# Float32 probabilities and values in the self attention of an eight-core transformer block, one power for its two norms, and waits ahead of the late GpSimd weight splits

## The edit

The exponentials of self attention are used in float32, with float32 values, in one product for each head; their split into two halves, and that of the values, are gone, and the four exponential tiles have a buffer each. The whole of a batch element's heads is normalised in one event. The layer norm and the RMS norm behind it take one GpSimd power instead of two in a row. The list of events is in another order. One of the second mixture's experts has its split moved from the merged stage to ex1, the three last low pieces of the merged stage are put behind `xr_ready` and `sq2_ready` of b = 1, and those of ex1 behind the choice of experts. GpSimd's clearing of q1 and q2 in ex0 is spread over its splits.

```diff
-M_LOADS = {"ex0": (0, M_STAGED), "at": (M_STAGED, 6), "ex1": (6, E1)}
-M_PIECES = {"at": range(0, 3 * 4), "ex1": range(3 * 4, 3 * E1)}
+M_LOADS = {"ex0": (0, M_STAGED), "at": (M_STAGED, 5), "ex1": (5, E1)}
+M_PIECES = {"at": range(0, 3 * 3), "ex1": range(3 * 3, 3 * E1)}
...
+CHOICE_STEPS = 21
+ARRAYS_AFTER = [13, 17, 21, 25]
...
             def _(pool):
                 for j in range(EARLY.stop, E0 * PIECES):
                     split_low(core, pool, j)
-
-                for q in (core.q1, core.q2):
-                    pool.memset(q[:], 0.0)
+                    if j in ARRAYS_AFTER:
+                        pool.memset((core.q1, core.q2)[ARRAYS_AFTER.index(j) // B][:, ARRAYS_AFTER.index(j) % B, :, :], 0.0)
...
-            (5, 0): [("chT", 0, 0), ("chT", 0, 1)], (5, 1): [("cwo", 0, 0), ("cwo", 0, 1), ("turns", 0, 0)],
-            (5, 2): [("sln1", 0, 0)], (6, 0): [("sln2", 0, 0)], (6, 2): [("sx", 0, 0)], (6, 3): [("cnorm", 1, 0), ("sqk", 0, 0)],
-            (7, 0): [("sturn", 0, 0)], (7, 2): [("shalf", 0, 0)],
-            (7, 3): [("chT", 1, 0), ("sq1T", 0, 0), ("skT", 0, 0), ("sv", 0, 0)],
-            (8, 0): [("smax", 0, 0), ("sq1T", 0, 1), ("skT", 0, 1)],
-            (8, 2): [("sq2T", 0, 0), ("smax", 0, 1), ("sq1T", 0, 2)], (8, 3): [("cnorm", 1, 1)]}
+            (5, 0): [("chT", 0, 0), ("chT", 0, 1)], (5, 1): [("cwo", 0, 0), ("cwo", 0, 1)], (5, 2): [("sln", 0, 0), ("turns", 0, 0)],
+            (6, 1): [("sxr", 0, 0)], (6, 3): [("sx", 0, 0), ("cnorm", 1, 0)], (7, 1): [("sqk", 0, 0)],
+            (7, 3): [("sturn", 0, 0), ("chT", 1, 0)],
+            (8, 2): [("shalf", 0, 0)],
+            (8, 3): [("sq1T", 0, 0), ("skT", 0, 0), ("cnorm", 1, 1), ("smax", 0, 0), ("skT", 0, 1), ("sq1T", 0, 1),
+                     ("chT", 1, 1), ("cwo", 1, 0), ("cwo", 1, 1), ("sln", 1, 0), ("smax", 0, 1), ("sv", 0, 0), ("sq2T", 0, 0),
+                     ("sq1T", 0, 2)]}
...
-    fill = {0: [("chT", 1, 1), ("cwo", 1, 0), ("cwo", 1, 1), ("sln1", 1, 0)], 1: [("sln2", 1, 0)],
-            2: [("sx", 1, 0), ("sout", 0, 0)], 3: [("sqk", 1, 0)]}
+    fill = {0: [("sxr", 1, 0)], 1: [("sx", 1, 0)], 2: [("sqk", 1, 0)]}
     for c in range(H1 // HG):
-        order += first(c - 1, "slow") + first(c, "sst") + first(c + 2, "smax") + first(c + 1, "sq2T") + first(c, "shigh")
-        order += first(c - 1, "spv") + first(c + 3, "sq1T") + fill.get(c, [])
-    order += [("slow", 0, 3), ("sturn", 1, 0), ("spv", 0, 3), ("shalf", 1, 0), ("sout", 0, 1), ("sq1T", 1, 0), ("skT", 1, 0),
-              ("shT", 0, 0), ("smax", 1, 0), ("sv", 1, 0), ("sq1T", 1, 1), ("skT", 1, 1), ("shT", 0, 1), ("smax", 1, 1),
-              ("sq2T", 1, 0), ("sq1T", 1, 2)]
-    fill = {0: [("swo", 0, 0), ("swo", 0, 1)], 1: [("shn", 0, 0)], 2: [("sout", 1, 0), ("srouter", 0, 0)],
-            3: [("shT", 1, 0)], 4: [("sout", 1, 1), ("shT", 1, 1), ("swo", 1, 0), ("swo", 1, 1), ("shn", 1, 0), ("srouter", 1, 0)]}
+        order += first(c, "sst") + first(c + 2, "smax") + first(c + 1, "sq2T") + first(c - 1, "spv") + first(c + 3, "sq1T")
+        order += fill.get(c, [])
+    order += [("sturn", 1, 0), ("spv", 0, 3), ("shalf", 1, 0), ("sout", 0, 0), ("sq1T", 1, 0), ("skT", 1, 0), ("shT", 0, 0),
+              ("smax", 1, 0), ("skT", 1, 1), ("sq1T", 1, 1), ("sv", 1, 0), ("smax", 1, 1), ("sq2T", 1, 0), ("sq1T", 1, 2)]
+    fill = {0: [("swo", 0, 0), ("swo", 0, 1)], 2: [("shn", 0, 0)], 3: [("srouter", 0, 0)],
+            4: [("sout", 1, 0), ("shT", 1, 0), ("swo", 1, 0), ("swo", 1, 1), ("shn", 1, 0), ("srouter", 1, 0)]}
     for c in range(H1 // HG + 1):
-        order += second(c - 1, "slow") + second(c, "sst") + second(c + 2, "smax") + second(c + 1, "sq2T") + second(c, "shigh")
-        order += second(c - 1, "spv") + second(c + 3, "sq1T") + fill.get(c, [])
+        order += second(c, "sst") + second(c + 2, "smax") + second(c + 1, "sq2T") + second(c - 1, "spv") + second(c + 3, "sq1T")
+        order += fill.get(c, [])
     return order
...
-M_HIGHS_AFTER = {("cx", 1, 0): 4, ("chigh", 0, 5): 1, ("chigh", 0, 11): 1, ("chigh", 1, 5): 1, ("shigh", 0, 0): 1,
-                 ("shigh", 0, 1): 1, ("shigh", 0, 2): 1, ("shigh", 1, 0): 1, ("shigh", 1, 1): 1}
-M_LOWS_AFTER = {("cq1T", 0, 0): 4, ("clow", 0, 4): 1, ("clow", 0, 10): 1, ("clow", 1, 4): 1, ("sx", 1, 0): 2, ("shn", 0, 0): 3}
+M_HIGHS_AFTER = {("cx", 1, 0): 5, ("chigh", 0, 5): 1, ("chigh", 0, 11): 1, ("sq2T", 0, 1): 1, ("sq2T", 0, 2): 1}
+M_LOWS_AFTER = {("cq1T", 0, 0): 4, ("clow", 0, 4): 1, ("clow", 0, 10): 1, ("sxr", 1, 0): 1, ("sturn", 1, 0): 2}
...
-        kk, sv = st.sb("kk", [S, B, 2, H1 * PAD], F16), st.sb("sv", [S, B, H1, 2 * VW], F16)
+        kk, sv = st.sb("kk", [S, B, 2, H1 * PAD], F16), st.sb("sv", [S, B, H1, VW])
...
-        spT = st.sb("spT", [S, 2, W])
-        sph, spl = (st.sb(n, [S, 2, W], F16) for n in ("sph", "spl"))
+        spT = st.sb("spT", [S, 4, W])
...
-                    if what == "sln1":
-                        pool.wait_ge(s_var, 2 * b + 1)
-                        pool.tensor_tensor(srstd[:, b:b + 1], sve[:, b:b + 1], core.half[0:S, 0:1], ALU.pow).then_inc(s_rstd, 1)
-                    if what == "sln2":
-                        pool.wait_ge(s_var, 2 * b + 2)
-                        pool.tensor_tensor(srms[:, b:b + 1], sms[:, b:b + 1], core.half[0:S, 0:1], ALU.pow).then_inc(s_rstd, 1)
+                    if what == "sln":
+                        pool.wait_ge(s_var, b + 1)
+                        pool.tensor_tensor(spower[:, b, :], spower[:, b, :], core.half[0:S, 0:2], ALU.pow).then_inc(s_power, 1)
+                    if what == "sxr" and b == B - 1:
+                        pool.wait_ge(xr_ready, b + 1)
+                    if what == "sturn" and b == B - 1:
+                        pool.wait_ge(sq2_ready, b + 1)
...
-                    if what == "sln1":
+                    if what == "sln":
 
                         dve.wait_ge(sums_ready, b + 1)
                         dve.bn_aggr(smoments[:, b, :], core.x_sums[:, b, :]).then_inc(s_stats, 1)
-                        dve.wait_ge(s_stats, 3 * b + 1)
-                        dve.tensor_scalar(sve[:, b:b + 1], smoments[:, b, 1:2], LN_EPS, None, ALU.add).then_inc(s_var, 1)
-                    if what == "sln2":
-
-                        dve.wait_ge(s_rstd, 2 * b + 1)
-                        dve.tensor_tensor(sms[:, b:b + 1], smoments[:, b, 1:2], srstd[:, b:b + 1], ALU.mult).then_inc(s_stats, 1)
-                        dve.wait_ge(s_stats, 3 * b + 2)
-                        dve.tensor_tensor(sms[:, b:b + 1], sms[:, b:b + 1], srstd[:, b:b + 1], ALU.mult).then_inc(s_stats, 1)
-                        dve.wait_ge(s_stats, 3 * b + 3)
-                        dve.tensor_scalar(sms[:, b:b + 1], sms[:, b:b + 1], RMS_EPS, None, ALU.add).then_inc(s_var, 1)
-                        dve.tensor_scalar(core.base[:, b, :], core.x[:, b, :], smoments[:, b, 0:1], srstd[:, b:b + 1],
+                        dve.wait_ge(s_stats, b + 1)
+                        var = smoments[:, b, 1:2]
+                        dve.tensor_scalar(spower[:, b, 0:1], var, LN_EPS, None, ALU.add)
+                        dve.tensor_scalar(spower[:, b, 1:2], var, 1.0 + RMS_EPS, LN_EPS * RMS_EPS, ALU.mult, ALU.add)\
+                           .then_inc(s_var, 1)
+                    if what == "sxr":
+
+                        dve.wait_ge(s_power, b + 1)
+                        dve.tensor_scalar(xn[:, b, :], core.x[:, b, :], smoments[:, b, 0:1], spower[:, b, 1:2],
+                                          ALU.subtract, ALU.mult).then_inc(xr_ready, 1)
+                        dve.tensor_scalar(core.base[:, b, :], core.x[:, b, :], smoments[:, b, 0:1], spower[:, b, 0:1],
                                           ALU.subtract, ALU.mult).then_inc(n_ready, 1)
-                    if what == "sx":
-                        dve.wait_ge(s_rstd, 2 * b + 2)
-                        dve.wait_ge(n_ready, b + 1)
-                        dve.tensor_scalar(xn[:, b, :], core.base[:, b, :], srms[:, b:b + 1], None, ALU.mult).then_inc(xr_ready, 1)
...
-                    if what == "sv":
-                        n = at("sv", b)
-                        dve.wait_ge(v_hi, n)
-                        dve.tensor_tensor(sv[:, b, :, VW:VW + HD1], by_head(bank_of("sv", b)[0:S, 0:D]), sv[:, b, :, 0:HD1],
-                                          ALU.subtract).then_inc(v_lo, 1)
...
-                    if what == "slow":
-
-                        n = at("slow", b, j)
-                        dve.wait_ge(sph_ready, n)
-                        after(dve, spv_written, n - 2)
-                        dve.tensor_tensor(spl[:, n % 2, :], spT[:, n % 2, :], sph[:, n % 2, :], ALU.subtract).then_inc(spl_ready, 1)
                     if what == "sout":
 
-                        n, hs = at("sout", b, j), slice(j * H1 // 2, (j + 1) * H1 // 2)
-                        o = bank_of("spv", b, 2 * j)[0:S, 0:H1 // 2 * 2 * VW].rearrange("p (h d) -> p h d", d=2 * VW)
```

(80 more changed lines are left out.)

## The program it belongs to

```python
x = x + jnp.tanh(g_xattn[1]) * _L1_xattn_ref(_layernorm(x, axis=-1), ctx_768, ctx_768, ...)
x = x + jnp.tanh(g_ffn[1]) * _L1_ffn_ref(_layernorm(x, axis=-1), ...)
# _L1_ffn_ref(x):
def attention(x, wq, wk, wv, wo, freqs_cis):          # 16 heads of 16
    q = apply_rope((x @ wq).reshape(B, S, NH, HD), freqs_cis)
    k = apply_rope((x @ wk).reshape(B, S, NH, HD), freqs_cis)
    v = (x @ wv).reshape(B, S, NH, HD)
    scores = jnp.einsum('bqhd,bkhd->bhqk', q, k) / np.sqrt(HD)
    attn = jax.nn.softmax(jnp.where(causal[None, None], scores, NEG), axis=-1)
    return jnp.einsum('bhqk,bkhd->bqhd', attn, v).reshape(B, S, H) @ wo
h = x + attention(rmsnorm(x, attn_norm_w), wq, wk, wv, wo, freqs_cis)
out = h + moe_ffn(rmsnorm(h, ffn_norm_w), router_w, w1, w2, w3)     # 8 experts, 2 of them for each token
```

## Where the time went without the edit

| what | value |
|---|---|
| time before, median of 3 | 413.63 us (413.29 to 427.57) |
| profiled execution, its own time | 413.06 us |
| span of the slowest core in it | 411.2 us (cores 408.3 to 411.2) |
| busy TensorE / VectorE / ScalarE / GpSimd | 80% / 59% / 49% / 40% |
| self attention and the end of cross attention | about 266 to 341 us of the span |
| 284 to 297 us: TensorE busy, VectorE busy | 5.70, 10.81 us |
| 297 to 305 us: TensorE busy, granted clock | 7.59 us, 0.50 |
| 318 to 326 us: TensorE busy, VectorE busy | 1.45, 7.49 us |
| 326 to 340 us: TensorE busy, granted clock | 9.02 us, 0.50 |
| 340 to 360 us: TensorE busy, granted clock | 14.77 us, 0.76 |
| 360 to 411 us: TensorE busy, granted clock | 47.95 us, 1.00 |

### Profiler output for the unedited kernel

How to read it: one execution, slowest core, us unless ns; L and a number is a source line. 1 busy time by engine, 2 the same in 40 slices (tenths; PEclk the granted TensorE clock), 3 DMA queues, 4 the chain that set the end, 5 groups by cost and what they waited for, 6 DMA issues and landing times. The chain is left out here.

```text
span 411.2 us, 7681 instructions; the slowest of 8 cores (408.3 to 411.2 us)
## 1 busy us (share of the span) xinstructions
PE 329.6 (80%) x2827; PEld 263.5 (64%) x2827; DVE 243.4 (59%) x535; ACT 202.3 (49%) x462; POOL 166.0 (40%) x101
## 2 busy tenths in 40 slices
PE   0989885892999999999994789667378358699996
PEld 0544663752989898988882467446336337599996
DVE  3487755448636352524413689655855735888963
ACT  2376652222566565656633678626435214546531
POOL 2000142100966564656890768532500502454600
PEclk9999999565799999999997599969858656899999
DMA  5599301940259999999962140400040220044000
GB/s 144 167 338 289 113 2 10 291 166 1 101 132 272 272 301 279 296 315 298 296 227 71 34 155 2 153 2 2 4 150 2 77 76 2 0 155 155 2 2 22
DMA packets 37036, 55.25 MB, mean 134 GB/s; under 512 B 2666, under 2 KB 27656, under 8 KB 36872
## 3 DMA queue, kind: packets, MB, share of 16 engines
q1 hardware_dynamic: 36472, 54.53, 44.3%
q10 hardware_dynamic: 528, 0.24, 0.2%
HBM read 53.38 MB, written 0.23 MB: 130 GB/s over the span
## 5 line engine op out<-in xcount | busy, mean ns | idle before, releaser
L775 POOL TENSOR_TENSOR w_first<-w_staged,w_first 128x1024 f16<-128x1024 f32 x32 | 70.2, 2215 | 65.9 <-ACT w_first L766 65.9
L1363 POOL TENSOR_TENSOR m_split<-w_staged,m_split 128x1024 f16<-128x1024 f32 x24 | 51.7, 2166 | 29.3 <-ACT m_split L1356 29.2
L1293 PE MATMUL ex_yb<-w_second,ex_h 128*128 128x256 f32 x256 | 59.2, 384 | 0.3 <-DVE ex_yf L1184 0.2
L1293 PEld LDWEIGHTS ex_yb<-w_second,ex_h 128*128 128x128 f32 x256 | 47.4, 190 | 6.3 <-issue 0.5
L1281 PE MATMUL ex_hid<-ex_xT,w_first 128*128 128x128 f16 x768 | 48.0, 225 | 1.2 <-ACT ex_xT L1225 0.8
L1281 PEld LDWEIGHTS ex_hid<-ex_xT,w_first 128*128 128x128 f16 x768 | 45.4, 101 | 4.0 <-issue 3.3
L1238 ACT ACTIVATE ex_h<-ex_hid,b 128x128 f32<-128x128 f32 x128 | 36.2, 370 | 13.9 <-PE ex_hid L1281 13.9
L1189 DVE SCALAR_TENSOR_TENSOR ex_y<-ex_yf,ex_slot_gate,ex_y 128x256 f16<-128x256 f32 x16 | 28.6, 1788 | 9.3 <-ACT ex_y L1252 9.3
L2138 PE MATMUL ex_z<-hT,m_split 128*128 128x224 f16 x192 | 25.4, 271 | 3.8 <-DVE ex_p L2064 3.8
L766 DVE CAST w_first<-w_staged 128x1024 f16<-128x1024 f32 x15 | 12.6, 843 | 24.5 <-DMA w_staged<-in_w 24.5
L2069 DVE TENSOR_TENSOR ex_split<-ex_p,ex_split 128x224 f16<-128x224 f32 x32 | 26.7, 834 | 0.2 <-ACT ex_split L2111 0.2
(11 more groups left out here) (353 smaller groups left out, 691.9 us busy)
## 6 DMA issues: line engine op xcount, KB each, us to landing
w_staged<-in_w SPq DMA_DIRECT2D x16, 1024.0 KB, 15.9
w_second<-in_w SPq DMA_DIRECT2D x16, 1024.0 KB, 14.4
w_staged<-in_m_w SPq DMA_DIRECT2D x24, 512.0 KB, 6.0
b<-in_b SPq DMA_DIRECT2D x1, 2048.0 KB, 11.5
xa_wl<-in_w0l SPq DMA_DIRECT2D x1, 768.0 KB, 13.0
k<-khi SPq DMA_DIRECT2D x16, 46.9 KB, 6.4
ctx<-in_ctx SPq DMA_DIRECT2D x2, 281.2 KB
rows<-in_rows SPq DMA_DIRECT2D x1, 544.5 KB, 17.4
```

Of the source, the lines that this page charges most:

```text
L775: eng.tensor_tensor(core.w_first[:, e % RING, 1, at], core.w_staged[:, e % STAGES, at], core.w_first[:, e % RING, 0, at], ALU.subtract).th ...
L1293: last = pe.matmul(yb[0:SLOTS, 0:D], h[:, e % 2, f, :], core.w_second[:, e % RING, f * D:(f + 1) * D], start=(f == 0), stop=(f == FC - 1))
L1363: eng.tensor_tensor(core.m_split[e][:, 1, n, :], core.m_staged[:, e % M_STAGED, n, :], core.m_split[e][:, 0, n, :], ALU.subtract).then_inc ...
```

## A guess before measuring

VectorE, not TensorE, was taken to set the pace where the change acts. Gains summed to 18 us; 1 us for weight loads and 1 us for ex1 against, 1 us for clock: 413.6 - 17 = 396.5 us, range 389 to 404 us.

## Timing with the edit

Faster: a run takes 5.4% less time than it did.

The changed kernel takes 391.0 us (390.74 to 391.44, 4 runs) against 413.59 us for the kernel before: ratio 0.9457, 95% interval 0.9439 to 0.9476, that is 22.6 us less. The forecast was 396.5 us in a range of 389 to 404 us. The profiled execution took 391.17 us; its slowest core is again core 2, with a span of 389.4 us.

A forecast was written before the change was run, and what follows sets the result against it.

The forecast's parts named there:

- The two holds of 4.5 and 6.0 us: Merged stage: two float32 SBUF operations of VectorE stand still during GpSimd's weight splits; the change removes both stalls, 10.5 us.
- Operations that read PSUM run on beside a piece: Behind the moved splits, the next VectorE operations read PSUM, which kept their usual time beside GpSimd; no separate size.
- Float32 at the end of the last element: Self attention's end: halves and two normalising operations go, about 2 us exposed; float32 products load weights longer, about 1 us against.
- TensorE's clock gives 1 us: TensorE's granted clock of 0.50 behind the stalls may rise and give 1 to 3 us; 1 us taken.
- The earlier output product of cross attention: Cross attention's output product of b = 1 comes earlier, 1.5 us.
- one power for two norms: b = 1's chain loses a power of 0.65 us and three small operations, 1.1 us.
- The wait in ex1: Choice of experts in ex1: the gate takes out two stalls of 1.7 and 1.8 us, 3 us.
- More low halves held in ex1: Three more splits in ex1 can each hold a VectorE low half by 1.4 us; expert 7's pieces just in time; costs 1 us.
- The rival way: Ex1 splits come too late, stalling TensorE; merged stage only trades waits: about 423 us; chance of slower 0.01.

## Review

### Why the prediction came out right, and where it was off

The kernel went from 413.6 to 391.0 us, 22.6 us faster; 17 us were forecast. The main cause is the one that was named: GpSimd's late weight splits no longer hold VectorE operations on which the whole merged stage waits. Moving those pieces, with nothing else of the change in place, took 11.4 us off (402.15 us in the one run of five whose cores all kept their clock; the undisturbed cores of the others agree). It is also what makes float32 pay: in the same kernel with float32 added the time is 394.57 us.

Set beside the forecast, the shortfall of 5.6 us is one term. The moved pieces were worth 11.4 us, with 10.5 us forecast (the holds, 1 us more for the clock, 1 us less for ex1); float32 on top of them 7.6 us, with 1 us forecast; and all the rest 3.6 us, with 5.6 us forecast. The 2 us too many in the last made up for a part of what float32 had too few, and that is luck.

- **The two holds of 4.5 and 6.0 us, both on the path: right.** Forecast 10.5 us, measured 11.4 us when only the pieces were moved, and that with a third hold left: the normalisation of the heads, which read SBUF in that kernel, took 1.72 instead of 0.29 us beside the pieces in their new place. In the other direction, three pieces put back into the changed kernel held one VectorE operation for 6.36 us and cost 10.1 us. The Trainium skill, "SBUF — State Buffer", section "Who interferes with whom", has VectorE and GpSimd share one pair of ports as an exclusive lock, with whoever comes first keeping it for its whole instruction. By that rule the VectorE operation should get through when the GpSimd one ends, and the traces agree: three pieces end at 312.99 us and the held operation at 313.14 us, two pieces at 295.66 us and the other at 295.81 us. But a hold can last more than one instruction: these two waited through all of the pieces in a row (6.36 us beside 6.28 us, 4.28 us beside 4.19 us). Others got through behind the first of three, as the normalisation of 1.72 us beside 6.34 us of pieces did. What decides between the two stays open.
- **Operations that read PSUM run on beside a piece: right.** A reduction from PSUM took 0.63 us beside a piece of 2.23 us, and the normalisation 0.42 us beside two of 4.21 us. The same section of that page of the Trainium skill names two SBUF inputs, or a two-port mode, as what brings VectorE into contention, and these have one SBUF input at most.
- **Float32 at the end of the last element, about 2 us, less 1 us for slower weight loads: far too small, and with it the sum.** Float32 is worth 1 to 2 us while the pieces stand where they stood, since a piece then holds the norm of b = 1 (4.28 us) in place of the low half (5.13 us), and 7.6 us once they are moved. The forecast priced only the ends of the two chains. On two cores that start within 0.2 us of each other, without and with float32, the pieces moved in both, float32 saved 2.5 us from b = 1's norm to its rotation (the rotary step behind the projection to q and k; 6.5 to 4.0 us). There the projection stands behind a product in TensorE's list that had waited for two halves, and with float32 it ran at full clock. It saved 1.2 us in the stretch behind that, where the hold of 1.72 us on the normalisation is gone, as this reads PSUM with float32 (0.29 us), and some 1 us each ahead of the norm, at the end of the stage and in ex1. The 7.6 us rest on one run with the pieces alone moved. The cost that the forecast named is there and larger: eight float32 product instructions of one group take 0.92 us where the eight float16 ones took 0.55 us, eight times over.
- **TensorE's clock gives 1 us: right beside the holds, too small for the whole.** Two holds less, with 1.4 us of a third left, gave 11.4 us, some 2 us more than the holds themselves. The rest of what the clock gave came with float32 and with the new order. The projection to q and k took 3.73 us for b = 1 before, still 3.4 to 3.7 us with the pieces alone moved, and 1.95 us with float32 as well; for b = 0 it took 3.60 us before, 3.73 us with both parts, and 1.88 us in the changed kernel. A hold does cost more than its length where the clock falls behind it: with float32 alone b = 1's norm was held 3.9 us and the stretch to its rotation was 7.1 us longer than with the pieces moved, with a granted clock of 0.50 against 0.78, where 0.50 is the 1.2 GHz level of the 2.4 GHz clock; and with the pieces put back behind the router's norm, 6.0 us of hold became 10.1 us of time, with the clock at 0.50 from 310 to 326 us. But this is no rate to price by: the two holds of the kernel before, 10.5 us, gave back 11.4 us, and at the rate of the last (10.1 us for 6.0) it would have been some 18 us. The Trainium skill, "TensorE: Matmul & The Clock Gate", section "HAM oscillation — how this bites in real kernels", describes how idle gaps send the array back to the low clock, so that the next work starts cold. The traces agree behind both holds, and show 0.50 also where no hold came before, as at the projection of b = 1 with the pieces alone moved.
- **The earlier output product of cross attention, 1.5 us, and one power for two norms, 1.1 us: about right together on the slowest core.** These, with ex1's wait, are worth 3.6 us (394.57 to 391.0 us); the clearing of q1 and q2 in ex0 and the split of the three late pieces into one and two are in this number too. It comes from few cores: without these parts five cores took 94.9 to 96.3 us for the merged stage, which is what all eight take with them (95.6 to 96.1 us), and three took 99.5 to 99.6 us. What sets these three apart stays open. In the traces the new order and the one power bring the output product of b = 1 forward by 4 to 5 us against b = 0's (24.7 to 26.2 us without them, 21.1 us with them); on the five cores nearly all of this is given back before the logits of b = 1, on the slowest 1.6 us. Within it lies a hold that the forecast overlooked: b = 0's norm took 2.10 us beside cross attention's low halves on GpSimd, and takes 0.41 us in the new order. How the 3.6 us divide between order and power was not tried.
- **The wait in ex1, 3 us: wrong.** Without it the changed kernel took 391.4 to 391.7 us, so it is worth 0.4 to 0.7 us at most. The small operation no longer held ahead of the experts' shares, and the share itself, save some 1.7 us each, but GpSimd starts three pieces at once behind the wait, and the update of x takes 2.71 instead of 0.75 us. Low halves of the experts, 0.38 us undisturbed, take 1.8 to 1.9 us either way, two of them in a row. The hold was moved, not removed: the forecast looked at what the wait frees, not at what runs when it opens.
- **More low halves held in ex1 by the pieces moved there, which come just in time, a cost of 1 us: about right.** From the logits of b = 1 to the end it took 70.6 to 70.7 us before and 70.3 to 71.7 us with the pieces alone moved, on the cores that kept their clock, so 1 us more at most. In the changed kernel it takes 69.7 to 70.3 us, and TensorE is busy for 39.3 of the 40 us from 342 us on.

The rival way, by which the pieces only trade one wait for another and stall TensorE in the dense stage, did not come about.

### What to carry to other kernels

Where GpSimd reads and writes SBUF in long instructions, look on VectorE's timeline for operations that last as long as they do, price each at its hold at least, look at the granted clock behind it, and put the GpSimd work beside VectorE operations that read PSUM. Before a part of the kernel is judged worthless, ask which hold its saving runs into: float32 was worth 1 to 2 us before the pieces were moved and 7.6 us after. A wait that lets GpSimd start later must be judged by what VectorE does when it opens.
